# Packing, tap products and instruction order of a fused shift-convolution and wavelet block

### What does this kernel compute?

```python
# layer 0
out = sign(x + bias0)                       # binary activation, forward value
s = conv3x3(out, scale0 * sign(w0)) \
  + conv3x3(shift4(out, 1), scale1 * sign(w1)) \
  + conv3x3(shift4(out, 3), scale2 * sign(w2))
# shift4 rolls four groups of 16 channels: down, up, right, left
out = bn(s) + x + bias1
x = where(out > 0, out, prelu_a * out) + bias2
# layer 1
ll, lh, hl, hh = haar_dwt(x)
fused = relu(bn1(conv1x1(concat(ll, lh, hl, hh), fusion_w)))
sp = conv7x7(concat(mean_c(fused), max_c(fused)))
spatial_out = sigmoid(sp) * fused
ch = sigmoid(mlp(mean_hw(spatial_out)) + mlp(max_hw(spatial_out)))
projected = relu(bn2(conv1x1(ch * spatial_out, proj_w)))
result = haar_idwt(projected) + x
```

### What does the change do?

The signs of the second image of a pair are multiplied by 1536 in a pass of its own on ScalarE (`weight_signs`), and VectorE packs with a plain addition of f16 operands. The two wrapped edges are written by one instruction whose access pattern steps over both (`edges`); the packing buffer has one spare element at each end. In `conv`, the third row of taps is computed with 64 rows of weights: tile one reads it from partitions 0 to 63, tile two reads the same row from partitions 64 to 127, where the weights are now present too, so four 64x64 products stand together. The loops of all engines are rewritten with the first and last pairs written out. `first_stage` takes the half as an argument, and the last addition of the last pair goes to GpSimd.

```diff
-CENTRE_FIRST = (1, 0, 2, 3, 5, 4)
+UPPER_ROWS = (1, 0, 2)
+LAST_ROW = (3, 5, 4)
...
-        pk = sb("pk", [P, 2, HH * RS], F16)
+        pkbuf = sb("pkbuf", [P, 2, HH * RS + 2], F16)
+        pk = pkbuf[:, :, 1:HH * RS + 1]
...
+        def edges(ap, step):
+
+            part, rows, cols = ap.ap
+            return bass.AP(ap.tensor, ap.offset, [part, rows, [step, 2], cols])
...
+            for p in range(4, PAIRS - 1):
+                upper(p - 1, 2)
+                load(p + 1)
+                base_plane(p)
+                column_shifts(p, 1)
+                store(p - 4, 0)
                 column_shifts(p, 2)
-                store(p - 4, 0)
-                column_shifts(p, 1)
                 row_shifts(p, 1)
+                store(p - 4, 1)
                 row_shifts(p, 2)
-                store(p - 4, 1)
                 upper(p, 1)
-                upper(p, 2)
...
-                if live(p + 2):
...
-                    load(p + 2)
-                base_plane(p + 1)
...
+            def weight_signs(pair):
+
+                if not live(pair):
+                    return
+                act.wait_ge(s_sgn, 3 * pair + 1)
+                nc.scalar.activation(sgn[:, 1, :], sgn[:, 1, :], ACT.Copy, scale=PACK).then_inc(s_sgn, 1)
...
-                for to, of, n in ((X0, 0, W), (0, W - HALO, HALO), (X0 + W, 0, HALO)):
-                    nc.vector.scalar_tensor_tensor(out=dst[:, :, to:to + n], in0=src[:, 1, :, of:of + n], scalar=PACK,
-                                                   in1=src[:, 0, :, of:of + n], op0=ALU.mult, op1=ALU.add).then_inc(s_pk, 1)
-
+                nc.vector.tensor_tensor(dst[:, :, X0:X0 + W], src[:, 1, :, :], src[:, 0, :, :], ALU.add).then_inc(s_pk, 1)
+
+            def pack_edges(pair):
+
+                if not live(pair):
+                    return
+                dst = pk[:, pair % 2, :].rearrange("p (r c) -> p r c", c=RS)
+                src = sgn[:, :, :].rearrange("p i (r w) -> p i r w", w=W)
+                nc.vector.tensor_tensor(edges(dst[:, :, 0:HALO], X0 + W), edges(src[:, 1, :, W - HALO:W], HALO - W),
+                                        edges(src[:, 0, :, W - HALO:W], HALO - W), ALU.add).then_inc(s_pk, 1)
...
+            for p in range(2, PAIRS - 2):
                 prelu(p, 0)
+                first_stage(p - 2, 1, 1)
+                second_stage(p - 2, 0, 0)
+                prelu(p, 1)
+                second_stage(p - 2, 0, 1)
+                add_a(p + 1, 0)
+                channel_maxima(p - 1)
+                add_a(p + 1, 1)
+                add_b(p + 1, 0)
+                second_stage(p - 2, 1, 0)
+                pack(p + 2)
+                second_stage(p - 2, 1, 1)
+                pack_edges(p + 2)
+                add_a(p + 1, 2)
+                add_a(p + 1, 3)
+                over_channels(p)
+                add_b(p + 1, 1)
+                add_a(p + 1, 4)
+                add_a(p + 1, 5)
+                add_b(p + 1, 2)
+                weight_pixels(p)
+                first_stage(p - 1, 1, 0)
...
-                for t in (j % DUOS * 2, j % DUOS * 2 + 1):
-                    for k in CENTRE_FIRST:
+                pair_of_tiles = (j % DUOS * 2, j % DUOS * 2 + 1)
+
+                def tap(t, k, f, rows, down, start, stop):
+                    row = f * HH + t * TR + down
+                    dx = k % 3 - 1
+                    a, b = max(0, -dx), W - max(0, dx)
+                    return nc.tensor.matmul(cv[f * C:(f + 1) * C, t, 0:TN].rearrange("p (r w) -> p r w", w=W)[:, :, a:b],
+                                            wl[rows, v, k, :], pl[rows, row:row + TR, X0 + a + dx:X0 + b + dx],
+                                            start=start, stop=stop)
+
+                for t in pair_of_tiles:
+                    for k in UPPER_ROWS:
                         for f in range(2):
...
+                            tap(t, k, f, slice(0, P), 0, k == UPPER_ROWS[0], False)
+                for k in LAST_ROW:
+                    for h, t in enumerate(pair_of_tiles):
+                        for f in range(2):
+                            one = tap(t, k, f, slice(h * C, (h + 1) * C), 2 - h, False, k == LAST_ROW[-1])
                 one.then_inc(s_conv, 1)
...
-        wtap[0, :, v], wtap[1, :, v, 0] = rows[:, 0::2], rows[:, 1]
+        wtap[0, :, v], wtap[1, :, v] = rows[:, 0::2], rows[:, 1:]
```

More of the change, by code:

```diff
@@ L235, in load @@
                 k = pair % SLOTS
+                if pair == SLOTS - 1:
+                    sp.wait_ge(s_set, 6)
                 if pair >= SLOTS:
@@ L250, in base_plane @@
                 pp = pair % 2
-                sp.wait_ge(s_pk, 3 * pair + 3)
+                sp.wait_ge(s_pk, 2 * pair + 2)
                 if pair >= 2:
@@ L321, in _ @@
             load(1)
-            for p in range(PAIRS + 4):
+            column_shifts(0, 1)
+            column_shifts(0, 2)
+            row_shifts(0, 1)
+            row_shifts(0, 2)
+            upper(0, 1)
+            upper(0, 2)
+            sp.dma_start(toep[:, :, :], band7).then_inc(s_toep, 16)
+            load(2)
+            base_plane(1)
+            column_shifts(1, 1)
+            column_shifts(1, 2)
+            row_shifts(1, 1)
+            row_shifts(1, 2)
+            upper(1, 1)
@@ new lines, in _ @@
+            upper(1, 2)
+            load(3)
+            base_plane(2)
+            column_shifts(2, 1)
+            column_shifts(2, 2)
+            row_shifts(2, 1)
+            row_shifts(2, 2)
+            upper(2, 1)
+            upper(2, 2)
+            load(4)
+            base_plane(3)
+            column_shifts(3, 1)
+            column_shifts(3, 2)
+            row_shifts(3, 1)
+            row_shifts(3, 2)
+            upper(3, 1)
+            for p in range(4, PAIRS - 1):
[4 more added lines that the diff above has]
+                store(p - 4, 0)
@@ L338, in _ @@
-                base_plane(p + 1)
+            upper(PAIRS - 2, 2)
+            base_plane(PAIRS - 1)
+            column_shifts(PAIRS - 1, 1)
+            store(PAIRS - 5, 0)
+            column_shifts(PAIRS - 1, 2)
+            row_shifts(PAIRS - 1, 1)
+            store(PAIRS - 5, 1)
+            row_shifts(PAIRS - 1, 2)
+            upper(PAIRS - 1, 1)
+            upper(PAIRS - 1, 2)
+            store(PAIRS - 4, 0)
+            store(PAIRS - 4, 1)
+            store(PAIRS - 3, 0)
+            store(PAIRS - 3, 1)
@@ L339, in _ @@
+            store(PAIRS - 2, 0)
+            store(PAIRS - 2, 1)
+            store(PAIRS - 1, 0)
+            store(PAIRS - 1, 1)
             for im in range(2):
@@ L352, in _, with first_stage @@
                 nc.gpsimd.memset(border[:, :, 1:H, X0 + W:RS], 0.0).then_inc(s_zero, 1)
-            def first_stage(l, k):
+            def first_stage(l, j, k):
                 if k == 0:
-                    pool.wait_ge(s_band, 4 * l + 2)
+                    pool.wait_ge(s_band, 4 * l + 2 + 2 * j)
                     if l:
@@ L360, in first_stage @@
                 rows = "p i (r w) -> p i r w"
[L361 to L364, removed]
+                to = half[:, :, j, :].rearrange("p i (r a w) -> p i r a w", a=2, w=W2)[:, :, :, k, :]
+                nc.gpsimd.tensor_tensor(to, band[:, :, 2 * j, :].rearrange(rows, w=W2),
+                                        band[:, :, 2 * j + 1, :].rearrange(rows, w=W2),
+                                        (ALU.add, ALU.subtract)[k]).then_inc(s_half[j], 1)
             def add_identity(l, i):
-                if i and l == PAIRS - 1:
-                    return
                 im = ORDER[i]
@@ L373, in add_identity @@
                   .then_inc(s_out[im], 1)
[L375 to L379, removed]
+            first_stage(0, 0, 0)
+            first_stage(0, 0, 1)
+            add_identity(0, 0)
+            for p in range(1, PAIRS):
+                add_identity(p - 1, 1)
+                first_stage(p, 0, 0)
+                first_stage(p, 0, 1)
+                add_identity(p, 0)
+            add_identity(PAIRS - 1, 1)
         @block.scalar
@@ L393, in signs @@
                 if pair:
-                    act.wait_ge(s_pk, 3 * pair)
+                    act.wait_ge(s_pk, 2 * pair)
                 nc.scalar.activation(sgn[:, im, :], xin[:, k, im, :], ACT.Sign, bias=pr[:, BIAS0:BIAS0 + 1]) \
                   .then_inc(s_sgn, 1)
+            def weight_signs(pair):
[3 more added lines that the diff above has]
+                nc.scalar.activation(sgn[:, 1, :], sgn[:, 1, :], ACT.Copy, scale=PACK).then_inc(s_sgn, 1)
             def quotients(p, j):
@@ L495, in _ @@
             act.wait_ge(s_pr, 16)
-            for p in range(-2, PAIRS + 3):
+            signs(0, 0)
+            signs(0, 1)
+            weight_signs(0)
+            act.wait_ge(s_w, 16)
+            nc.scalar.activation(wl[:, :, :, :].rearrange("p a b c -> p (a b c)"), wstage, ACT.Sign).then_inc(s_wl, 1)
+            act.wait_ge(s_set, 3)
+            nc.scalar.activation(tmp[:, 6:12], tmp[:, 0:6], ACT.Sqrt).then_inc(s_sqrt, 1)
```

(249 more changed lines are left out.)

27 lines of the change are left out of this document (6 added, 21 removed).

### What does the profiler show before the change?

One profiled execution on the slowest core, in us unless ns is written; L12 is line 12 of the kernel. 1 busy time (PEld: TensorE's weight loads), 2 busy tenths in 40 slices (PEclk: granted clock), 3 DMA queues, 4 the chain that ended last, 5 costly groups with the idle time before them and its releaser, 6 DMA issues. The chain is left out here.

```text
span 555.1 us, 10536 instructions
## 1 busy us (share of the span) xinstructions
PE 428.6 (77%) x4320; PEld 252.9 (46%) x4320; DVE 462.4 (83%) x423; ACT 298.3 (54%) x358; POOL 210.3 (38%) x77
## 2 busy tenths in 40 slices
PE   0448889898798959898789879896789869886440
PEld 0324455545464625565355544554455635543210
DVE  1645697999899995999699986999699978989745
ACT  4123657666466645666466636666466637373330
POOL 5000000336352724254433635254234535263753
PEclk9968999989899997999898978999899989897765
DMA  8988889777999889887989799877989767641344
GB/s 228 207 174 190 175 160 215 131 171 153 203 225 212 192 176 251 173 176 144 224 189 221 169 197 229 193 160 149 225 199 212 151 155 156 154 95 23 94 116 116
DMA packets 26832, 96.85 MB, mean 174 GB/s; under 512 B 8616, under 2 KB 9008, under 8 KB 26784
## 3 DMA queue, kind: packets, MB, share of 16 engines
q1 hardware_dynamic: 26784, 96.18, 78.6%
HBM read 27.82 MB, written 25.69 MB: 96 GB/s over the span
## 5 line engine op out<-in xcount | busy, mean ns | idle before, releaser
L775 PE MATMUL cv<-planes,wl 128*64 128x385 f16 (+1 forms) x2304 | 224.5, 350 | 57.9 <-DMA planes<-planes 32.3
L775 PEld LDWEIGHTS cv<-planes,wl 128*64 128x64 f16 x2304 | 151.1, 115 | 118.1 <-issue 36.5
L372 POOL TENSOR_TENSOR res<-res,xin 128x1568 f32<-128x1568 f32 x31 | 110.2, 3555 | 220.6 <-DVE res L711 220.6
L633 DVE SCALAR_TENSOR_TENSOR xin<-cv,scale,xin 128x784 f32<-128x784 f32 x96 | 96.7, 1025 | 51.6 <-PE cv L786 51.1
L362 POOL TENSOR_TENSOR half<-band 128x784 f32<-128x784 f32 x32 | 92.8, 2921 | 114.7 <-ACT band L418 114.7
L408 ACT ACTIVATE qb<-cv 128x784 f16<-128x784 f32 x96 | 77.3, 819 | 74.0 <-PE cv L775 73.7
L644 DVE SCALAR_TENSOR_TENSOR xin<-qb,bscale,xin 128x1568 f32<-128x1568 f16 x48 | 100.0, 2084 | 0.0
L711 DVE SCALAR_TENSOR_TENSOR res<-half,obias 128x784 f32<-128x784 f32 x64 | 76.9, 1226 | 5.2 <-DMA out<-res 5.1
L418 ACT ACTIVATE band<-lb,bias,inv 128x784 f32<-128x784 f32 x64 | 62.6, 1003 | 16.1 <-PE lb L896 15.3
L455 ACT ACTIVATE neg<-xin,nkbias 128x1568 f32<-128x1568 f32 x32 | 51.3, 1602 | 30.8 <-DVE xin L655 18.9
L655 DVE SCALAR_TENSOR_TENSOR xin<-neg,calpha,xin 128x1568 f32<-128x1568 f32 x32 | 58.9, 1841 | 3.6 <-ACT neg L455 3.6
(11 more groups left out here) (77 smaller groups left out, 255.3 us busy)
## 6 DMA issues: line engine op xcount, KB each, us to landing
out<-res SPq DMA_DIRECT2D x64, 392.0 KB, 4.8
xin<-in_x SPq DMA_DIRECT2D x30, 784.0 KB, 9.9
planes<-pk SPq DMA_DIRECT2D x64, 217.0 KB, 5.4
planes<-planes SPq DMA_DIRECT2D x32, 434.0 KB, 6.5
planes<-pk SPq DMA_DIRECT2D x128, 54.1 KB, 3.9
planes<-planes SPq DMA_DIRECT2D x32, 106.6 KB, 2.7
planes<-planes SPq DMA_DIRECT2D x32, 102.7 KB, 2.7
xin<-in_x SPq DMA_DIRECT2D x4, 392.0 KB, 6.1
```

What stands on the lines that cost most here:

```text
L372: nc.gpsimd.tensor_tensor(res[:, im, :], res[:, im, :], xin[:, l % SLOTS, im, :], ALU.add) \
L633: nc.vector.scalar_tensor_tensor(out=duo_rows(p, j).rearrange("p (a b) -> p a b", b=TN), in0=cv[:, t:t + 2, 0:TN], scalar=scale[:, v:v + 1 ...
L775: one = nc.tensor.matmul(cv[f * C:(f + 1) * C, t, 0:TN].rearrange("p (r w) -> p r w", w=W)[:, :, a:b], wl[:, v, k, :], pl[:, row:row + TR, ...
```

### How fast was the old version?

| | |
|---|---|
| median of 3 runs | 559.42 us (558.93 to 563.57) |
| profiled execution | 556.87 us |
| its span | 555.1 us |
| PE busy | 428.6 us (77%) |
| VectorE busy | 462.4 us (83%) |
| ScalarE busy | 298.3 us (54%) |
| GpSimd busy | 210.3 us (38%) |
| main DMA queue, share of 16 engines | 78.6% |
| mean granted TensorE clock | 0.917 |

### What did the forecast say?

The prediction took VectorE and TensorE's waits for shifted planes to bound the kernel in turn, DMA close behind. From 559.4 us it took 18 us for packing and 10 us for recovered waits, giving 531 us, range 515 to 549.

### Did it help?

New time over old: 0.9635, so faster.

The changed kernel takes 539.85 us (median of 4, 538.60 to 540.79) against 559.2 us; the ratio is 0.9635, with a 95% interval of 0.9583 to 0.9687. Later ratios are each against runs of the kernel before on the same chip. A ratio is taken from fast runs alone, those within 1.5% of the fastest run of their kernel, while a median is over all runs. Ratios are turned into microseconds with 559.2 us, so the change is worth 20.4 us.

The account below looks back on a forecast made before the run.

Parts of the forecast that it names:

- the term of 18 us: Packing on VectorE, full in the short stretch: a plain f16 addition and one edge pass save about 1.1 us per pair.
- the term of 10 us: VectorE's 23.9 us of waits for TensorE's corrections: shorter convolutions, earlier shifts and a load not behind a store recover 10.
- DMA "close behind": DMA engines at 0.85 to 0.91 in both middle stretches, taken as close behind VectorE and TensorE's waits.
- Order, counted within the 10 us: Shifts of the first variant issued earlier and the load no longer behind a fresh store, no separate size given.
- Off the path, as said: ScalarE gains a pass of some 1.6 us per pair beside sign passes of 50.9 us, without cost in time.
- The way to the other side: Unchanged DMA chain: late pack edge or blocking store puts a 4 us plane wait into every pair, near 575 us; slower 0.04.

### Why was the prediction right in sum and wrong in its terms?

The forecast was 531 us with a range of 515 to 549 us and 0.88 for faster by over 1%. The time was 539.85 us, in the range, but the gain was 20 us where 28 had been summed, and most of it came from the other term. That the sum landed in the range is in part luck: the term of 18 us was too large and the term of 10 us too small.

**The main cause.** The new taps, the third row of taps as four 64x64 products, bring the largest share of the gain. Alone in the old order they took the kernel to 0.9837 of before (9.1 us), while the packing alone gave 0.9944 (3.1 us, with an interval that includes no change at all) and the new order alone 1.0149 (8.3 us slower). Put back alone in the changed kernel, the old taps cost 15.5 us, the old packing 7.8 us. Packing and taps together in the old order gave 0.9730 (15.1 us), and the order on top of them the last 5.3 us, with 1 to 10 us as its interval. Over all combinations of the other two parts the taps are worth 9.1, 12.0, 15.5 and 21.0 us, the packing 3.1, 6.0, 7.8 and 13.3 us.

**What bounds a pair.** The prediction said VectorE and TensorE's waits in turn, with DMA "close behind". The traces show a chain that spans two pairs: packing on VectorE, the planes' transfers, the first convolution of the second variant (the one that reads the first shifted plane), TensorE's corrections, the additions on VectorE, and then the packing two pairs on. Wherever this convolution waited for its plane in the middle of the span, it started 23.8 to 26.5 us after its own packing had ended, in the kernel before, the changed one and all the variants. In the changed kernel a packing ends at 321.98 us and the convolution starts at 346.54 us, 24.6 us later; in the kernel before the numbers are 303.13 and 328.77 us, 25.6 us. With the packing alone, a packing ended at 304.4 us, the convolution started at 329.47 us, and the packing two pairs on ended at 366.0 us; these 61.6 us are one pair of 27.3 us and one of 34.3 us. That this chain, and nothing beside it, sets the time is read from the traces; no run shortened it. VectorE at 27.29 of 27.80 us looked like the bound of the short pair, but each short pair was paid for in the next.

**Packing, 18 us on VectorE's full path: this step failed.** The size of the work was nearly right: 34.4 us became 19.7 us, 0.92 us per pair where 1.1 had been estimated. The large pass went from 1784 to 964 ns; the Trainium skill (VectorE: DVE Perf Modes, the perf-mode tier table) has tensor_tensor at two elements per cycle for 16-bit operands in SBUF, and the trace agrees: the new pass takes 0.54 of the time of the old one. But VectorE's full path wasn't, by itself, the path of the time. With the packing alone, the pairs ran 27.3 us and then 34.3 us, with a plane wait of 3.67 us, two convolution steps of 4.13 and 3.90 us behind it in place of 2.21 us each at the full clock, and 7.01 us of VectorE idle. Of 14.7 us less work 3 us reached the time alone, 8 us beside taps and order, and 13 us in the new order with the old taps (from 1.0149 to 0.9912 of before).

**Taps, worth 10 us of recovered waits: the term was too small.** The convolutions lost 41.8 us of busy time, 2.6 us per pair, where up to 3.5 had been reckoned, and the time gained 9 to 21 us by what else was in. The gain didn't come the way it had been counted, as 10 of the 23.9 us in which VectorE waited for corrections in the middle of the span: these waits are still 22.4 us. What fell there is TensorE's wait for shifted planes, from 20.1 to 8.9 us. In the kernel with the packing alone, the convolution of a pair behind a long one came 27.7 to 29.1 us after its packing, where one that waited for its plane came after 25.0 to 26.2 us; with packing and taps in the old order nearly all of them came after 25.1 to 26.6 us. So the shorter convolutions let TensorE catch up, and most pairs became even. Part of this is the clock: in the kernel with the packing alone the two steps behind such a wait took 5.8 to 8.3 us together in five cases of six, in the kernel with packing and taps mostly 3.7 us, and at the full clock the taps make only 0.8 us of this difference. How the effect splits between the two is read from the traces and not isolated: new taps in only the two steps of the second variant brought 4.2 of the 15.5 us, which is about their share of the steps.

**What the prediction didn't have: the clock.** It acts in two places. In the changed kernel TensorE idles for 1.96 and 0.64 us ahead of the fusion, the granted clock in it is 0.50, and the fusion takes 5.50 us in place of 3.04 us; over the kernel the fusions grew by 14 us, from 54.8 to 68.8 us (65.7 us with the taps alone, 60.8 us with the order alone). This isn't the loss that it looks like. With the idle time filled by dummy products the fusion ran at 1.00 and the undisturbed pairs took 27.5 us, but the next convolution then waited 4.12 us for its plane, ran at 0.50 itself, and the whole took 0.9888 of before, 14 us more than without filling. The slow fusion only fills time in which the plane isn't there yet. The other place is the two convolution steps behind a plane wait. In the filled kernel a wait of 2.88 us with steps of 1.83 us gave a pair of 29.5 us, and a wait of 3.01 us with steps of 3.3 us one of 33.9 us. In the kernel before, a wait of 2.95 us with a granted clock of 1.00 behind it gave a pair of 30.3 us, and one of 3.25 us with 0.58 behind it one of 33.7 us. The steps themselves are 2.9 and 2.7 us of these differences of 4.4 and 3.4 us. So part of what made the pairs long, in the kernel before too, was the low clock behind the wait, and not the wait alone.

**Order, counted within the 10 us.** With the shifts of the first variant first and the second upper copy last, the convolutions that waited for their plane started 23.9 to 25.4 us after their packing, where with the same packing and taps in the old order it was 25.4 to 26.4 us. Beside both other parts the order brought 5.3 us, and its interval is wide (1 to 10 us). In the two traces the 14 pairs from the first to the last fusion take 398.6 and 403.1 us, and the old order has two pairs above 31 us where the new one has one; whether the shorter distance does this was not isolated. Without the new packing and taps the same order is 8.3 us slower; the trace (an execution of 557.17 us) has no pair above 31.7 us and doesn't show why.

**Off the path, as said.** The pass of the weights on ScalarE took 1.51 us per pair (24.1 us in all), and VectorE's only wait for it, 5.6 us, is that of the first packing at 14 us.

**The way to the other side,** a plane wait in every pair and 575 us, didn't come, though plane waits of that size are what the long pairs begin with.

### What carries over to other kernels?

Two iterations that are short and long in turn can be one loop over both: look for the transfer that the long one waits for and measure from the instruction that started it, not from the wait. An engine that is full only in the short iteration may give back little of what is saved on it: here 3 of 14.7 us alone, and more once other parts had changed. When an engine gets faster, ask whether the operand that it will reach earlier is there, and whether its new idle time lowers its clock. Compare iterations with the same wait: what differs behind the wait is a cost of its own.

### What did the runs show of the hardware?

- Issuing is not free: one queue spent 24 us on 26 transfers of a pair (0.51 to 1.6 us each), and cutting the loads to an eighth left that as it was. The Trainium skill (DMA: Bandwidth & Descriptors, Issuing engines are not separate DMA queues) calls the issue time usually small relative to the transfer; here one issue is short beside the 2.4 to 10 us in which a transfer lands, which agrees, but the 24 us of issues in a row are most of a pair of 27.5 to 34 us.
- A DMA share of 0.89 was no limit: at 0.70 the same waits and the same time were measured (0.9892 and 0.9888 of before).
- Less idle time on TensorE and a higher granted clock (0.96 against 0.93 in the middle of the span) came with a time 14 us longer.
- After idle times of nearly the same length the granted clock can differ: two convolution steps took 3.66 us together after a wait of 2.88 us and 6.59 us after one of 3.01 us, in one trace.
